# Attribute products of the last graph network made in the two graph convolutions, kept in DRAM, and gathered onto

## The edit

The product of the wide attributes leaves `stage_messages`. Each `stage_aggregate` makes half of them: beside every second chunk's one-hot product TensorE makes one attribute product (two f32r matmuls), ScalarE copies it from PSUM to SBUF between its copies of indices, and SyncE loads the attributes and stores the products, two chunks at a time, to a DRAM tensor `z_edges` of 272 x 128 rows of 2 KB. The one-hot products get four PSUM banks in place of eight, the attribute products two. The weights are prepared in a stage of their own ahead of the convolutions. In `stage_messages` SyncE loads a chunk of `z_edges` into the slot, and both gathers add onto it; VectorE's addition is gone, the copy of the turned hidden rows (`hTh`) moves from ScalarE to VectorE, and ScalarE's first tanh waits for the second gather itself.

```diff
-def stage_aggregate(nc, c, name, table):
+def stage_aggregate(nc, c, name, table, part):
+
 
     s = edge_sems(c, name)
     s_hot, s_add = c.sem(f"{name}_onehot"), c.sem(f"{name}_added")
-    LATE = 4
+    s_z, s_zc = c.sem(f"{name}_attr_product"), c.sem(f"{name}_attr_copied")
+    s_attr, s_zst = ([c.sem(f"{name}_{n}{h}") for h in range(2)] for n in ("attr_in", "attr_stored"))
+    LATE, SUMS, ZR, Z0 = 3, 4, 4, part * (NCH // 2)
...
+        @block.sync
+        def _(sp):
+            def step(k, u):
+                if live(k * U + u, NCH) and u % 4 == 0:
+                    h, n = u // 4, k * 2 + u // 4
+                    wait(sp, s_z, 2 * n - 2)
+                    lo = Z0 * P + n * 2 * P
+                    a = c.turned[:, lo:lo + 2 * P] if isinstance(n, int) else c.turned[:, bass.ds(lo, 2 * P)]
+                    sp.dma_start(c.eTz[:, 2 * h * P:2 * (h + 1) * P].bitcast(F32), a).then_inc(s_attr[h], 16)
+                j, v, r = back(k, u, 6)
+                if live(j, NCH) and v % 4 == 0:
+                    h, n = v // 4, r * 2 + v // 4
+                    wait(sp, s_zc, 2 * n + 2)
+                    lo = Z0 * P + n * 2 * P
+                    to = c.z_edges[lo:lo + 2 * P, :] if isinstance(n, int) else c.z_edges[bass.ds(lo, 2 * P), :]
+                    sp.dma_start(to.rearrange("(c p) d -> p c d", p=P), c.zS[:, 2 * h:2 * h + 2, :]).then_inc(s_zst[h], 16)
+            run_steps(sp, NCH, step, lag=6)
+            for h in range(2):
+                sp.wait_ge(s_zst[h], 16 * (NCH // U))
+
         @block.scalar
         def _(act):
-            copy_indices(nc, c, act, NCH, source, s)
+            half = U // 2
+
+            def step(k, u):
+                if live(k * U + u, NCH) and u % half == 0:
+                    h = u // half
+                    for v in range(u, u + half):
+                        wait_apart(act, s.got[v], 16 * k, s.copier)
+                    nc.scalar.activation(c.idx[:, h * half:(h + 1) * half], source(k * 2 + h, half),
+                                         ACT.Copy).then_inc(s.idx, 1)
+                j, v, r = back(k, u, 2)
+                if live(j, NCH) and v % 2 == 0:
+                    n = r * ZR + v // 2
+                    wait(act, s_z, n + 1)
+                    if v % 4 == 0:
+                        wait(act, s_zst[v // 4], 16 * r)
+                    nc.scalar.activation(c.zS[:, v // 2, :], c.ps[:, SUMS + (v // 2) % 2, :], ACT.Copy).then_inc(s_zc, 1)
+            run_steps(act, NCH, step, lag=2)
 
         @block.tensor
         def _(pe):
             def step(k, u):
                 i = k * U + u
                 wait(pe, s_hot, i + 1)
-                wait(pe, s_add, i - U + 1)
+                wait(pe, s_add, i - SUMS + 1)
                 wait(pe, s.got[u], 16 * (k + 1))
-                nc.tensor.matmul(c.ps[:, u, :], c.hot[:, u, :], c.G[:, u, 0:D], start=True, stop=True).then_inc(s.used, 1)
+                nc.tensor.matmul(c.ps[:, u % SUMS, :], c.hot[:, u, :], c.G[:, u, 0:D], start=True, stop=True).then_inc(s.used, 1)
+                if u % 2 == 0:
+                    n = k * ZR + u // 2
+                    if u % 4 == 0:
+                        wait(pe, s_attr[u // 4], 16 * (k + 1))
+                    wait(pe, s_zc, n - 1)
+                    z, e = c.ps[:, SUMS + (u // 2) % 2, :], c.eTz[:, (u // 2) * P:(u // 2 + 1) * P]
+                    nc.tensor.matmul(z, e, c.W1ch[:, :], start=True, stop=False)
+                    nc.tensor.matmul(z, e, c.W1cl[:, :], start=False, stop=True).then_inc(s_z, 1)
             run_steps(pe, NCH, step)
 
         @block.vector
...
                     acc = tile_of(c.ACC, t)
                     wait(dve, s.used, j + 1)
                     wait(dve, s_add, j)
-                    nc.vector.tensor_tensor(acc, acc, c.ps[:, slot, :], ALU.add).then_inc(s_add, 1)
+                    nc.vector.tensor_tensor(acc, acc, c.ps[:, slot % SUMS, :], ALU.add).then_inc(s_add, 1)
...
+def stage_edge_weights(nc, c, w1c):
+
+    s_w, s_fill, s_high = (c.sem(f"edge_w_{n}") for n in ("in", "filled", "high"))
+    with nc.Block() as block:
+        @block.sync
+        def _(sp):
+            sp.dma_start(c.S[0:EA, 0, :], w1c).then_inc(s_w, 16)
+            sp.dma_start(c.S[EA:2 * EA, 0, :], w1c).then_inc(s_w, 16)
+
+        @block.gpsimd
+        def _(pool):
+            nc.gpsimd.memset(c.W1cl[:, :].bitcast(F32), 0.0).then_inc(s_fill, 1)
+
+        @block.vector
+        def _(dve):
+            dve.wait_ge(s_w, 32)
+            nc.vector.tensor_copy(c.W1ch[:, :], c.S[:, 0, :]).then_inc(s_high, 1)
+            dve.wait_ge(s_fill, 1)
+            dve.wait_ge(s_high, 1)
+            nc.vector.tensor_tensor(c.W1cl[0:EA, :], c.S[0:EA, 0, :], c.W1ch[0:EA, :], ALU.subtract)
...
-def stage_messages(nc, c, table, table_xr, w1c, w2, b2):
+def stage_messages(nc, c, table, table_xr, w2, b2):
...
-                if u % QUARTER == 0:
-                    n, h = k * (UM // QUARTER) + u // QUARTER, (u // QUARTER) % 2
-                    wait(sp, s_z, QUARTER * (n - 1))
-                    lo = n * QUARTER * P
-                    a = c.turned[:, lo:lo + QUARTER * P] if isinstance(n, int) else c.turned[:, bass.ds(lo, QUARTER * P)]
-                    sp.dma_start(c.eT[:, h * QUARTER * P:(h + 1) * QUARTER * P].bitcast(F32), a).then_inc(s_attr[h], 16)
+                i = k * UM + u
+                wait(sp, s_hT, i - UM + 1)
+                rows = c.z_edges[i * P:(i + 1) * P, :] if isinstance(i, int) else c.z_edges[bass.ds(i * P, P), :]
+                sp.dma_start(c.SG[:, u, :], rows).then_inc(s_attr[u], 16)
             run_steps(sp, NCH, step, unroll=UM)
 
         @block.gpsimd
...
                         nc.gpsimd.tensor_copy(c.idxl[:, v:v + QUARTER], field(n, 0)).then_inc(s_idxl, 1)
                         nc.gpsimd.tensor_copy(c.idxr[:, v:v + QUARTER], field(n, 5)).then_inc(s_idxr, 1)
                         wait_apart(pool, s_idxl, n + 1, s_passed)
-                    wait_apart(pool, s_hT, i - UM + 1, s_passed)
+                    wait_apart(pool, s_attr[v], 16 * (r + 1), s_passed)
                     pool.indirect_dma_start(out=c.SG[:, v, :], out_offset=None, in_=table,
-                                            in_offset=bass.IndirectOffsetOnAxis(ap=c.idxl[:, v:v + 1], axis=0)
-                                            ).then_inc(s_left[v], 16)
+                                            in_offset=bass.IndirectOffsetOnAxis(ap=c.idxl[:, v:v + 1], axis=0),
+                                            compute_op=ALU.add).then_inc(s_left[v], 16)
                 j, v, r = back(k, u, LATER, UM)
                 if live(j, NCH):
                     if v % QUARTER == 0:
...
                     wait(pe, s_m, j + 1)
                     wait(pe, s_acc, j - 1)
                     nc.tensor.matmul(c.ps[:, B_A + v % 2, :], c.hotm[:, v % 2, :], c.O[:, v, :], start=True, stop=True).then_inc(s_agg, 1)
-                j, v, r = back(k, u, 1, UM)
-                if live(j, NCH):
-                    if v % QUARTER == 0:
-                        wait(pe, s_attr[(v // QUARTER) % 2], 16 * (r * (UM // QUARTER // 2) + v // QUARTER // 2 + 1))
-                    wait(pe, s_s, j - 1)
-                    z, e = c.ps[:, B_Z + v % 2, :], c.eT[:, v % 8 * P:(v % 8 + 1) * P]
-                    nc.tensor.matmul(z, e, c.W1ch[:, :], start=True, stop=False)
-                    nc.tensor.matmul(z, e, c.W1cl[:, :], start=False, stop=True).then_inc(s_z, 1)
             run_steps(pe, NCH, step, lag=L_AGG, unroll=UM)
 
         @block.scalar
         def _(act):
-            def copies(k, u):
-                j, v, _ = back(k, u, L_HC, UM)
-                if live(j, NCH):
-                    wait(act, s_hT, j + 1)
-                    wait(act, s_o, j - 1)
-                    nc.scalar.activation(c.hTh[:, v % 2, :], c.ps[:, B_H + v % 2, :], ACT.Copy).then_inc(s_hc, 1)
-
             def step(k, u):
                 g, v = k * (UM // GR) + u // GR, u % GR
                 odd = (u // GR) % 2
...
 
                 def tanh1(h):
                     if first:
-                        wait(act, s_s, GR * one + 4 * h + 4)
+                        for w in range((1 - odd) * GR + 4 * h, (1 - odd) * GR + 4 * h + 4):
+                            wait_apart(act, s_both[w], 16 * (k + odd), s_landed)
                         wait(act, s_h, GR * (one - 2) + 4 * h + 4)
                         nc.scalar.activation(q1[h], x1[h], ACT.Tanh, scale=0.5).then_inc(s_t1, 1)
 
...
                     if second:
                         wait(act, s_a2, 2 * two + h + 1)
                         nc.scalar.activation(q2[h], q2[h], ACT.Sin, scale=-2.0, bias=c.half[:, 1:2]).then_inc(s_r2, 1)
-                copies(k, u)
                 if v == 0:
                     if first or second:
                         nc.scalar.preload_act_table_set("exp_and_others")
...
                     wait(dve, s_o, j + 1)
                     wait(dve, s_agg, j - UM + 1)
```

(52 more changed lines are left out.)

## The computation

```python
def gcn_conv(x, edge_index, W, b):           # L2, called twice
    h = x @ W
    ...
    norm = dis[src] * dis[dst]
    msg = h[src] * norm[:, None]
    out = jax.ops.segment_sum(msg, dst, num_segments=n)
    return out + b

# L3
edge_feat = jnp.concatenate([x[src], x[dst], edge_attr], axis=-1)   # 512 + 512 + 64
h = mish(edge_feat @ W1 + b1)
messages = mish(h @ W2 + b2)
agg = jax.ops.segment_sum(messages, dst, num_segments=x.shape[0])
```

## Baseline

| | |
|---|---|
| time, median of 3 runs | 7271.33 us (7270.94 to 7293.95) |
| profiled execution, its own time | 7282.14 us |
| profiled execution, span | 7280.4 us |
| mean granted TensorE clock | 0.904 |
| busy: PE, DVE, ACT, POOL | 77%, 70%, 44%, 54% |
| q0 (gathers and scatters): bytes, share of 16 DMA engines | 596.42 MB, 32.4% |
| q1 (plain transfers): bytes, share of 16 DMA engines | 145.25 MB, 5.8% |

### Its profile

How to read it: one execution, slowest core, us unless ns; L and a number is a source line. 1 busy time by engine, 2 the same in 40 slices (tenths; PEclk the granted TensorE clock), 3 DMA queues, 4 the chain that set the end, 5 groups by cost and what they waited for, 6 DMA issues and landing times. The chain is left out here.

```text
span 7280.4 us, 117490 instructions
## 1 busy us (share of the span) xinstructions
PE 5613.2 (77%) x18120; PEld 2921.4 (40%) x18121; DVE 5071.0 (70%) x13553; ACT 3168.6 (44%) x9729; POOL 3935.7 (54%) x5273
## 2 busy tenths in 40 slices
PE   0054786899885898895889884688886899999973
PEld 0044223444442444442444442123223677777631
DVE  4044773688887688887588888775752688888815
ACT  0032001366663366663266664001011688888822
POOL 4777770476772377772377773574730655555300
PEclk9999998888887888887898887899998899999986
DMA  4031761233331233332133332674742766666300
GB/s 123 28 112 48 220 198 55 68 87 85 88 85 54 63 85 86 86 86 59 58 89 88 88 83 70 177 207 141 207 113 100 153 130 131 131 130 131 68 36 33
DMA packets 278065, 742.49 MB, mean 102 GB/s; under 512 B 52947, under 2 KB 53331, under 8 KB 277733
## 3 DMA queue, kind: packets, MB, share of 16 engines
q0 software_dynamic: 211712, 596.42, 32.4%
q1 hardware_dynamic: 66276, 145.25, 5.8%
HBM read 661.51 MB, written 79.97 MB: 102 GB/s over the span
## 5 line engine op out<-in xcount | busy, mean ns | idle before, releaser
L660 POOL DMA_INDIRECT G<-table_att,idx x864 | 898.0, 1039 | 521.0 <-issue 268.7
L991 PE MATMUL ps<-G,Wt 128*128 128x512 f32 x1728 | 1033.9, 684 | 0.1
L505 PE MATMUL ps<-W,xT 128*128 128x512 f32 x1792 | 809.2, 602 | 5.6 <-ACT xT L466 5.2
L750 PE MATMUL ps<-G,hot 128*128 128x512 f32 x1088 | 592.7, 635 | 243.0 <-DMA G<-table,idx 226.2
L687 POOL DMA_INDIRECT G<-table,idx x544 | 520.6, 957 | 395.4 <-ACT idx L675 228.8
L1034 DVE SCALAR_TENSOR_TENSOR ACC<-ACC,scale,ps 128x512 f32 x864 | 638.2, 739 | 25.5 <-ACT PT L926 5.2
L910 POOL TENSOR_SCALAR hot<-iota,local 128x128 f32<-128x128 f32 x864 | 580.0, 671 | 69.1 <-POOL attr L901 43.5
L973 PE MATMUL ps<-XRh,oT 128*128 x864 | 470.2, 544 | 190.7 <-ACT eT L935 101.4
L1020 DVE SCALAR_TENSOR_TENSOR R<-S,attB 128x512 f32<-128x512 f32 x864 | 601.0, 696 | 5.9
L1010 DVE TENSOR_TENSOR S<-ps,G 128x512 f32<-128x512 f32 x864 | 585.9, 678 | 25.9 <-PE ps L975 22.9
L940 ACT ACTIVATE Wt<-ps 128x128 f32<-128x128 f32 x864 | 239.5, 277 | 737.2 <-PE ps L986 736.4
(11 more groups left out here) (247 smaller groups left out, 13853.2 us busy)
## 6 DMA issues: line engine op xcount, KB each, us to landing
attrs_turned<-eTs SPq DMA_DIRECT2D x68, 256.0 KB
eT<-attrs_turned SPq DMA_DIRECT2D x68, 256.0 KB
G<-table_att,idx POOLq DMA_INDIRECT x864, 3.4
table_att<-out SPq DMA_DIRECT2D x48, 260.0 KB, 2.0
by_dst<-pads SPq DMA_DIRECT2D x17, 560.0 KB
wide<-by_dst SPq DMA_DIRECT2D x1, 9520.0 KB, 26.5
G<-table,idx POOLq DMA_INDIRECT x544, 3.7
wide<-in_edge_attr_dram SPq DMA_DIRECT2D x1, 8192.0 KB
```

The costliest lines, as they stand in the source:

```text
L505: last = nc.tensor.matmul(c.ps[:, 2 + 2 * o + u, :], c.xT[:, slot, b * P:(b + 1) * P], c.W[:, outputs[o][0][s], b * D:(b + 1) * D], start= ...
L660: pool.indirect_dma_start(out=c.G[:, u, 0:width], out_offset=None, in_=table, in_offset=bass.IndirectOffsetOnAxis(ap=c.idx[:, u:u + 1], ax ...
L750: nc.tensor.matmul(c.ps[:, u, :], c.hot[:, u, :], c.G[:, u, 0:D], start=True, stop=True).then_inc(s.used, 1)
L991: nc.tensor.matmul(c.ps[:, B_O + v % 2, :], c.Wt[:, v % 2, :], c.G[:, v, 0:D], start=True, stop=True).then_inc(s.used, 1)
```

## Expected

It took a loop through ScalarE to bound the sums and the DMA engines to bound the messages: 7271 + 190 (sums) - 35 (messages) + 5 (weights' stage) = 7431 us; predicted 7430, range 7310 to 7560.

## Measured

Change in run time: +5.4%.

The changed kernel takes 7673.12 us (median of 4 runs, 7658.06 to 7687.23), the kernel before 7278.11 us beside it; the ratio is 1.054, 95% interval 1.051 to 1.057. The change makes the kernel 395 us slower. The profiled execution took 7658.06 us, its span is 7656.4 us.

The account below looks back on a forecast made before the run.

Parts of the forecast that it names:

- The loop: Convolutions' sums: indices for later gathers wait for a product's copy; four chunks take 6.4 us against 5.07, 1.6 a chunk.
- The DMA load in the sums: Convolutions' sums: half a 256 KB store beside every gather raises a chunk from 1.6 to perhaps 1.65 us.
- The messages: Message stage: two accumulating gathers and a load take the DMA engines 4.2 us; 4.3 to 4.4 a chunk, 35 us less.
- TensorE's own pace without the two products: Message stage: a chunk needs 0.46 us less on TensorE, 4.0 against 4.46, which alone would give 125 us.
- The weights' own stage: Preparing the weights in a separate stage ahead of the convolutions adds about 5 us.

## Review

### Why the prediction was wrong

I forecast 7430 us (7310 to 7560), a slower kernel; it took 7673 us. The direction was right. Two steps failed: in the two convolutions' sums the loop through ScalarE and the load on the DMA engines were priced too low (forecast 190 us more, measured 311), and the messages, which were to gain 35 us, lost 28 from first to last transpose.

The main cause of the outcome is an ordering on ScalarE in the two convolutions' sums. ScalarE copies the row indices for the next four gathers only after it has copied the attribute product of a chunk among the last four, so that GpSimd, the DMA, TensorE and ScalarE go round one loop for every four gathers. With the copies put six steps behind in place of two, and nothing else changed, the sums (first gather of the first convolution to last of the second) went from 1083 to 866 us; the kernel before took 772. The same edit with a sixteenth of the product rows stored brought them to 778.

In the kernel before, the first index copies of the sums and the gather that waited for them (start us, us, engine, line):

```profile
4594.40 0.31 ACT L675 ACTIVATE idx<-rec 128x4 int32<-128x4 int32 x2 [28.31 <-PEq L93]
...
4595.43 0.95 POOL L687 DMA_INDIRECT G<-table,idx  x1 [142.55 <-ACT idx L675]
```

- *The loop, said to close at 6.4 us per four gathers.* The mechanism was right and its size too small: the changed kernel's turns took 7.36 us on average. The term most mis-sized is the index copy with all hand-overs, said to be about 0.7 us and measured at 1.23; of that, 1.17 pass from the start of the index copy to the next gather. The kernel before had shown it, 1.03 us in the two lines above. The stretch from a gather's start to the use of its rows was 3.9 us for the 3.6 of the forecast, the two products 1.6 for 1.46. Part of both belongs to turns in which the granted clock was low, and the forecast had no such term: turns with slowed products in them or just before took 8.2 us, the others 7.0. With only a sixteenth of the product rows stored, the clock at 0.99 and the loop left in place, the sums were still 240 us above those of before.
- *The DMA load in the sums, said to add 0.05 us a chunk.* The cost was larger. With the copies six steps behind, the sums took 778 us with a sixteenth of the rows stored, and 866 and 842 us in two kernels that store all: 64 to 88 us for 544 chunks, 0.12 to 0.16 us each. Loads, stores and gathers share the engines, as the Trainium skill's page "DMA: Bandwidth & Descriptors" says in "Issuing engines are not separate DMA queues"; the trace agrees, since with the stores that SyncE issues GpSimd's gathers landed after a median of 4.5 us, and with a sixteenth of their bytes after 3.9 to 4.0. But a busy DMA is not the whole of it. The granted clock was 0.93 to 0.97 with all rows stored and 0.99 with few. At the full clock, with all rows stored and the DMA share at 0.96, a chunk took 1.29 us, and at a clock of 0.88 it took 1.51. TensorE was busy 143 of 160 us in the first of these stretches, so it has little room to make up for slowed products. Why the clock was lower with the stores is not shown.
- *The messages, said to run at 4.3 to 4.4 us a chunk, limited by the DMA engines' 4.2 us.* This step failed. They ran at 4.57, above the 4.39 of before on the same count (first gather to first gather), and that was not set by the DMA engines: with the second gather issued two steps behind the first, in place of one, all transfers fitted into 4.09 us a chunk at a DMA share of 0.99. The share of the changed kernel, 0.92 of 4.57, is the 4.2 I had worked out, but a busy share is not a bound on the pace. What I left out is that the first gather, now accumulating behind a load, lands after 5.8 to 5.9 us in place of 3.4. GpSimd issues in order and the second gather must find the first one landed; one step behind it stood 0.54 us a chunk (71 us in 131). It may not simply be issued sooner: "Rules for kernel authors" on the Trainium skill's page "DMA: Bandwidth & Descriptors" asks to wait for the earlier DMA's semaphore wherever an accumulating DMA meets another access of the same bytes. Every kernel run here waits so, and none shows what happens otherwise.
- *TensorE's own pace without the two products, 4.0 us, and the 125 us that it alone would give.* This was near, and a little high as a gain. With the wait out of the way TensorE is busy 593 of 600 us at 4.09 us a chunk, and the messages are 92 us shorter than before, first to last transpose.
- *The weights' own stage, said to cost 5 us.* This was right: from the last gather of the attention rounds (three rounds of gathers ahead of the sums) to the first gather of the sums the trace shows 5.9 us more than before.

One thing stays open. The attention rounds, whose code the change does not touch, took 3100 us in the trace before, 3123 in the changed kernel's and 3148 to 3230 in those of the experiments. No run isolated the reason, and executions of one kernel differ too, by 88 us among four of the kernel in which only the second gather was moved. So the stages' own times, and not the kernels' totals, carry the account above, and even those are of one execution each: the sums of the changed kernel and of that one, with the same code, took 1083 and 1109 us. With both waits taken away the kernel took 7312 us, 0.5% above the kernel before (0.3 to 0.7%): its trace has the sums 69 us longer, the messages 96 us shorter and the attention rounds 65 us longer.

### What to carry to other kernels

Before work is put on an engine with time to spare, look at what that engine releases: ScalarE was busy 4% of the sums before the change, but it fed the gathers, and a copy that waits for a late product, put ahead of an index copy, makes a loop of the whole pipeline. Count each turn from issue to issue, with landing and hand-overs, and put the late consumer far enough behind. When a transfer is made slower to land (accumulating, or beside more traffic), move what waits for it further behind: here one step more took a landing that grew from 3.4 to 5.8 us out of the pace. The DMA share of 0.92 did not say that the pace was the DMA's. And before TensorE is given work in a stage where it is nearly full, price the stage at a lowered clock too.

### What the runs showed of the hardware

- From the end of an index copy on ScalarE (0.2 us) to the start of the indirect gather on GpSimd that waits for it passed 0.81 to 0.98 us in the changed kernel's sums, with a median of 0.97 in 136 cases.
- An accumulating gather of 128 rows of 2 KB held GpSimd for 1.55 us, a plain one into the same buffer for 0.99. The plain one landed after a median of 3.4 us. An accumulating one landed after 4.8 us in the kernel before, where plain gathers ran beside it; after 5.4 in the changed kernel with only 8 of 128 rows of each load (DMA share 0.85), where both gathers accumulate; and after 5.8 to 6.9 beside the full loads (DMA share 0.92 to 0.99).
- The attention rounds' gathers have a median of 1019 ns in the kernel before and 1030 to 1032 in all kernels after it, from the same source line and tensor. In the same rounds the granted clock, for a stretch of like work, went from 0.86 to 0.85 (changed) and 0.82 (product copies six steps behind). The columns are the stretch, its length, busy us of PE, PEld, DVE, ACT and POOL, the granted clock, the DMA share and GB/s:

```profile
1350.00:4453.00 3103.00, 2642.34 (x8389) 1268.53 (x8389) 2570.59 (x8211) 1769.18 (x7848) 1910.29 (x3241) 0.86 0.29 80
```

```profile
1350.00:4475.00 3125.00, 2663.53 (x8392) 1276.48 (x8392) 2578.60 (x8216) 1768.19 (x7849) 1913.04 (x3239) 0.85 0.29 79
```

```profile
1350.00:4585.00 3235.00, 2777.99 (x8392) 1322.32 (x8393) 2601.22 (x8217) 1771.89 (x7850) 1959.39 (x3244) 0.82 0.28 77
```

The lines are of the kernel before, the changed one and the one with product copies six steps behind; the count of matmuls is 8389 to 8392 in all three. The lower clock and the longer time go together; which brings the other, and why these kernels differ in code that they share, was not tried.
